# The normalisation at the end of each stage on GpSimd, item by item

### What does this kernel compute?

```python
def _layernorm(x, axis=-1, eps=1e-05):
    m = jnp.mean(x, axis=axis, keepdims=True)
    v = jnp.var(x, axis=axis, keepdims=True)
    return (x - m) / jnp.sqrt(v + eps)
...
x = _layernorm(x + _L0_attn_ref(x, ...), axis=-1)            # stage 0: linear attention
x = _layernorm(x + _L0_xattn_ref(x, ctx_768, ...), axis=-1)  # stage 1: cross attention
x = _layernorm(x + _L0_ffn_ref(x, ...), axis=-1)             # stage 2: routed experts
x = _layernorm(x + _L1_attn_ref(x, ...), axis=-1)            # stage 3: self attention
x = _layernorm(x + _L1_xattn_ref(x, ctx_768, ...), axis=-1)  # stage 4: cross attention
x = _layernorm(x + _L1_ffn_ref(x, ...), axis=-1)             # stage 5: heads and experts
```

### What was edited?

`normalise` moves from VectorE's program to GpSimd's with the same operands. GpSimd takes it up in each stage ahead of `add_row`, waiting for each item's `rstd`; VectorE goes from one item's statistics to the next item's sum, and from the last to the next stage. In the second round VectorE waits, ahead of its first write to `zs`, until the round before is normalised.

```diff
--- before.py
+++ after.py
@@ -1160,23 +1160,14 @@
                     i = v.bn_aggr(mv[:, it, t], stats[:, it, t])
                 i.then_inc(*S["var_made"].up(now))
 
-            def normalise(now, s):
-
-                for it in items:
-                    v.wait_ge(*S["rstd_made"].at(now, s * ITEMS + it + 1))
-                    if s == 0 and now.round:
-                        v.wait_ge(*S["stored"].at(now, 0))
-                    for t in tiles:
-                        i = v.tensor_scalar(xs[:, it, t], zs[:, it, t], mv[:, it, t, 0:1], rstd[:, it, t:t + 1],
-                                            ALU.subtract, ALU.mult)
-                    i.then_inc(*S["x_made"].up(now))
-
             def layernorm(now, s):
                 for it in items:
                     v.wait_ge(*S["y_made"].at(now, s * ITEMS + it + 1))
                     x_old = x_in if s == 0 else zs if s == 1 else xs
                     if s == 1:
                         v.wait_ge(*S["x_biased"].at(now, it + 1))
+                    if s == 0 and now.round:
+                        v.wait_ge(*S["x_made"].at(now, 0))
                     i = v.tensor_tensor(zs[:, it].rearrange("p t d -> p (t d)"), Y(it),
                                         x_old[:, it].rearrange("p t d -> p (t d)"), ALU.add)
                     if s == 0:
@@ -1186,7 +1177,6 @@
                         i.then_inc(*own.next())
                         v.wait_ge(*own.all())
                     variance(now, it)
-                normalise(now, s)
 
             def linear_attention(now):
                 for it in items:
@@ -1475,7 +1465,6 @@
                                                op0=ALU.mult, op1=ALU.add).then_inc(*own.next())
                     v.wait_ge(*own.all())
                     variance(now, it)
-                normalise(now, 3)
 
             def heads_and_experts(now):
                 for j in sides:
@@ -1495,7 +1484,6 @@
                     pair_of_items(now, p)
                 for it in items:
                     variance(now, it)
-                normalise(now, 5)
 
             def pair_of_items(now, p):
                 pn = now.pair(p)
@@ -1588,6 +1576,17 @@
                         pool.tensor_tensor(p, p, over(x_rs[it][:, both], 3, KV), ALU.mult
                                            ).then_inc(*S["x_norm"].up(now))
 
+            def normalise(now, s):
+
+                for it in items:
+                    pool.wait_ge(*S["rstd_made"].at(now, s * ITEMS + it + 1))
+                    if s == 0 and now.round:
+                        pool.wait_ge(*S["stored"].at(now, 0))
+                    for t in tiles:
+                        i = pool.tensor_scalar(xs[:, it, t], zs[:, it, t], mv[:, it, t, 0:1], rstd[:, it, t:t + 1],
+                                               ALU.subtract, ALU.mult)
+                    i.then_inc(*S["x_made"].up(now))
+
             def add_row(now, s, name):
 
                 for it in items:
@@ -1609,13 +1608,19 @@
 
             for r in range(ROUNDS):
                 now = Now(r)
+                normalise(now, 0)
                 add_row(now, 0, "bo")
                 cross_attention(now, 0)
+                normalise(now, 1)
                 for g in steps:
                     weigh(now, g)
+                normalise(now, 2)
                 add_row(now, 2, "s_bv")
+                normalise(now, 3)
                 cross_attention(now, 1)
+                normalise(now, 4)
                 add_row(now, 4, "m_bv")
+                normalise(now, 5)
         return S.rises()
```

### Where does the old version spend its time?

The page is one execution under the profiler, slowest core; times in us unless marked ns, Lnnn a source line. Parts: engine busy times, 40 slices in busy tenths (PEclk is TensorE's granted clock), DMA queues, the critical chain, the costliest instruction groups (busy, mean ns, idle before and its releaser), DMA issues.

```text
span 2159.1 us, 30654 instructions
## 1 busy us (share of the span) xinstructions
PE 1659.8 (77%) x12416; PEld 1250.5 (58%) x12416; DVE 1533.0 (71%) x3073; ACT 885.9 (41%) x1801; POOL 213.5 (10%) x156
## 2 busy tenths in 40 slices
PE   4577888888887666787947588888888875668786
PEld 3446777777775453444525477777777753544443
DVE  2767788878776857748377577788878759575564
ACT  4334444444443432161562334444444353313424
POOL 0230000000000220000003200000000002300000
PEclk9686999999998885898978879999999988769998
DMA  3000000000000000000000000000000000000000
GB/s 128 20 1 1 1 1 1 1 1 1 1 1 1 8 1 0 1 1 1 1 20 1 0 1 1 1 1 1 1 1 1 1 1 1 1 0 1 2 1 21
DMA packets 11341, 12.38 MB, mean 6 GB/s; under 512 B 1856, under 2 KB 10816, under 8 KB 10944
## 3 DMA queue, kind: packets, MB, share of 16 engines
q1 hardware_dynamic: 11200, 10.42, 1.6%
HBM read 8.32 MB, written 2.10 MB: 5 GB/s over the span
## 4 chain that ended last, share of the span: by engine, by line
DVE 45%; PE 37%; ACT 12%; POOL 3%; issue 2%; SPq 1%; DMA 0%; DVEq 0%
DVE arena L1521 7%; PE PS L662 6%; PE PS L696 6%; PE PS L836 5%; DVE arena L1451 3%; PE PS L864 3%; POOL arena L1588 3%; PE PS L620 3%; DVE xs L1170 3%; PE PS L547 3%; DVE arena L1266 2%; DVE stats L1156 2%; DVE arena L1278 2%; DVE arena L1427 2%; ACT arena L1028 2%
## 5 line engine op out<-in xcount | busy, mean ns | idle before, releaser
L1133 ACT ACTIVATE arena<-PS 128x512 f32<-128x512 f32 x256 | 133.4, 623 | 252.4 <-PE PS L836 252.3
L1557 DVE SCALAR_TENSOR_TENSOR arena<-PS,arena 128x128 f32<-128x128 f32 x224 | 63.6, 344 | 159.2 <-PE PS L864 159.2
L662 PE MATMUL PS<-arena 128*128 128x128 f32 (+1 forms) x1024 | 138.1, 294 | 34.5 <-DVE arena L1414 34.5
L1451 DVE SCALAR_TENSOR_TENSOR arena<-PS,consts 128x512 f32<-128x512 f32 x256 | 160.2, 678 | 4.9 <-PE PS L687 4.9
L662 PEld LDWEIGHTS PS<-arena 128*128 128x128 f32 x1024 | 134.1, 211 | 39.9 <-DVE arena L1451 39.9
L1607 POOL TENSOR_TENSOR arena<-arena 128x512 f32<-128x512 f32 x64 | 68.4, 1071 | 839.3 <-DVE arena L1368 839.3
L810 PE MATMUL PS<-arena 32*128 32x256 f32 x1024 | 99.7, 520 | 56.3 <-DVE arena L1521 45.5
L1521 DVE TENSOR_REDUCE arena<-PS 128x8 f32<-128x2048 f32 x64 | 142.1, 2286 | 0.3
L696 PE MATMUL PS<-arena 128*128 128x128 f32 (+3 forms) x1024 | 120.3, 276 | 21.2 <-DVE arena L1451 21.2
L696 PEld LDWEIGHTS PS<-arena 128*128 128x128 f32 x1024 | 116.7, 192 | 27.3 <-DVE arena L1451 27.0
L1016 ACT ACTIVATE arena<-PS 128x512 f32<-128x512 f32 x64 | 38.2, 597 | 215.1 <-PE PS L620 215.1
(11 more groups left out here) (244 smaller groups left out, 4043.4 us busy)
## 6 DMA issues: line engine op xcount, KB each, us to landing
weights<-w_pack SPq DMA_DIRECT2D x1, 3592.0 KB, 11.7
x_in<-x SPq DMA_DIRECT2D x8, 256.0 KB, 6.3
out<-xs SPq DMA_DIRECT2D x8, 256.0 KB, 2.4
consts<-const_pack SPq DMA_DIRECT2D x1, 1448.0 KB, 13.9
ctx_k<-ctx_tok SPq DMA_DIRECT2D x8, 48.0 KB, 2.3
ctx_t<-ctx_T SPq DMA_DIRECT2D x8, 48.0 KB, 2.4
wctx<-w_ctx SPq DMA_DIRECT2D x1, 192.0 KB, 11.6
bexp<-b_experts SPq DMA_DIRECT2D x1, 64.0 KB, 14.4
```

Source lines behind the costliest of these rows:

```text
L662: pe.matmul(bank(j, 0)[:, at:end], lhsT=g_A[j][:, h, b], rhs=g_s[j][:, at:end], start=True, stop=True)
L1133: act.activation(m_P[j][:, 4 * (n % 2) + h].rearrange("p k t -> p (k t)"), bank(j, h), ACT.Exp, scale=float(SD) ** -0.5).then_inc(*S[f"m_e ...
L1451: i = v.scalar_tensor_tensor(g_A[j][:, :, b], in0=bank(j, 0, 4)[:, :, b * CAP:(b + 1) * CAP], scalar=sign, in1=over(K("causal"), 1, GH), o ...
```

### How fast was the old version?

| | before |
|---|---|
| time, median of 3 runs | 2165.36 us |
| profiled execution: its own time | 2160.86 us |
| profiled execution: span | 2159.1 us |
| TensorE busy | 1659.8 us (77%) |
| VectorE busy | 1533.0 us (71%) |
| ScalarE busy | 885.9 us (41%) |
| GpSimd busy | 213.5 us (10%), 156 instructions |
| chain of work that ended last | DVE 45%; PE 37%; ACT 12%; POOL 3% |
| of it, the normalisation (L1170) | 3% |

### What did the forecast say?

It took each stage's end, where the change acts, as a serial stretch: VectorE's statistics, normalisation, TensorE's transposes, next matmuls. Two rounds of 14.7 + 4.1 us gain 37.6 us; with some given back, 2131 us, between 2117 and 2156.

### Did it help?

About level: a run takes 0.48% more time than it did.

The changed kernel takes 2174.26 us (median of 5 runs, 2172.39 to 2175.18) against 2164.09 us before (5 runs, 2160.92 to 2167.15): a ratio of 1.0048, 95% interval 1.0033 to 1.0062. It is slower by 10 us, where 34 us less were forecast.

A forecast was written before the change was run, and what follows sets the result against it.

The forecast's parts named there:

- the price of GpSimd's normalising operation: Stage ends on GpSimd: about 0.45 us for 128 columns and 1.8 us an item, keeping up with VectorE's 1.9 us.
- gain of 4.9 us: End of stage 0: last item ready at 92.15 us instead of 97.05; stages 0, 2 and 4 together 14.7 us a round.
- The forecast's own way to a loss: GpSimd takes 1 us an operation, 4 us an item; stage 0 ends 3.6 us later, six stages 2187 us; slower: chance 0.15.
- the additions that come behind: Row additions of stages 0, 2 and 4 come behind, where nothing waits at once; delaying GpSimd's next products gives some gain back.
- Stages 1 and 5, which the forecast set to nothing: Stage 1, paced by ScalarE: some half a us, left out; stage 5: nothing, four items close together, GpSimd needs 7.2 us.
- sixteen operations take 7.27 us on VectorE: Normalisation at stage ends: 7.27 us where GpSimd's 1.3 us row additions come between, 4.16 us where they don't.
- the gain forecast for stage 3: End of stage 3: VectorE goes straight on to its next statistics, 4.1 us earlier a round.

### Why the forecast of a gain turned into a loss

**The main cause: an item costs 3.1 us on GpSimd, not 1.8 us.** The kernel took 2174.3 us, 10 us more than before, where 2131 us were forecast. The forecast took the price of GpSimd's normalising operation from two products of another form, by a straight line through 512 and 1024 columns, and got 0.45 us for 128 columns. The operation, which scales by two operands a partition, took 0.79 us, so an item 3.12 us and a stage's four items 12.4 us. That is slower than VectorE hands them over (1.9 us each), and the last item of stage 0 was ready 12.6 us after the first factor, against 12.4 us before. The whole gain of 4.9 us forecast for each of the stages 0, 2 and 4 hung on this one term. The forecast's own way to a loss, an operation of 1 us, named the right term with a larger number. But it put the loss into later ends of all six stages, and those of stages 0, 2, 3 and 4 came out about level; the loss arose in stages 1 and 5 and behind stage 0, as told below.

That this term carries most of the error shows when it is mended. With one operation of 128x512 an item, 2.08 us (this kernel normalises all four tiles with the mean and factor of the first), all else as in the change, the kernel took 2134.7 us, a ratio of 0.9875 to before, although a product of VectorE behind stage 0 stood 12.0 us as in the changed kernel. With each item normalised on GpSimd by two broadcast products of 128x512, 1.04 us each and 2.16 us an item, which gives the full result, it took 2131.7 us, a ratio of 0.986; there the product no longer stood. That this meets the forecast of 2131 us is partly chance: an item still cost more than 1.8 us, stages 2 and 4 gained 3.2 and 4.3 us in the second round and not 4.9, and the heads and experts with the end of the kernel took 6.3 us more than before. Stretches of the second round, by the start times of the same instructions in the chain of waits (the first from the first transposes of the round in the timeline, at 1087.33, 1091.10 and 1069.42 us; the last to the end of the span):

| stretch, us | before | changed | two products |
|---|---|---|---|
| stage 0 and the cross attention up to its weighted sums | 126.97 | 131.55 | 124.26 |
| stage 1, routing | 50.85 | 52.43 | 50.16 |
| experts of stage 2 | 461.89 | 460.31 | 462.14 |
| end of stage 2 to the values of stage 3 | 32.38 | 31.59 | 29.14 |
| stage 3 and the cross attention | 96.68 | 96.14 | 91.90 |
| stage 4 up to the expert biases | 55.86 | 55.73 | 51.53 |
| stage 5 to the end | 247.14 | 254.55 | 253.45 |

Lines of the chains from which the table is read, first of the kernel before, then of the changed one, then of that with two products an item (start us, us, engine, output, line):

```profile
1214.30 13.82 PE PS L547 x64
1265.15 3.78 PE PS L594 x16
...
1759.42 3.57 PE PS L433 x32
...
1856.10 13.82 PE PS L547 x64
...
1911.96 7.13 PE PS L762 x8
```

```profile
1222.65 13.81 PE PS L547 x64
...
1275.08 3.78 PE PS L594 x16
...
1766.98 3.57 PE PS L433 x32
...
1863.12 13.82 PE PS L547 x64
...
1918.85 7.13 PE PS L762 x8
```

```profile
1193.68 13.81 PE PS L547 x64
1243.84 3.78 PE PS L594 x16
...
1735.12 3.57 PE PS L433 x32
...
1827.02 13.81 PE PS L547 x64
1878.55 7.13 PE PS L762 x8
```

**A term that the forecast named but sized too low: the additions that come behind.** It left some 3 us for them (37.6 us of gain, 34 us forecast), for a delay of GpSimd's own next products. They did more, and to another engine: GpSimd ran four additions and eight products of the cross attention without a pause, and VectorE's first product there stood 12.03 us in place of 0.7 to 1.75 us, so the softmax began 3.65 us later in the first round (116.28 against 112.63 us), although the stage's end had begun 0.5 us earlier. With the additions put behind the cross attention the products alternated again and the kernel took 2169.1 us, 1.0030 of before in place of 1.0048; with only a semaphore wait between the additions, 2166.6 us, 1.0019. The page "SBUF — State Buffer" of the Trainium skill, section "Summary: rules for kernel authors", says that when VectorE has two inputs in SBUF while GpSimd's instruction reads SBUF, the one that issues second is fully blocked until the first has finished. The alternation at 1.7 us agrees; a product that is kept out for some ten instructions goes beyond it, and here the trace decides.

**Stages 1 and 5, which the forecast set to nothing, lost by the same price.** In stage 1 ScalarE took up an item each 1.65 us behind VectorE, and GpSimd gives one each 3.1 us, so routing came 1.6 us later in each round (52.43 against 50.85 us). At the end of the kernel the items came 1.2 us apart; from the first statistics of stage 5 to the end of the span it took 17.0 us (2156.37 to 2173.4) in place of 11.6 us (2147.46 to 2159.1), 5.4 us more. At 1.8 us an item this end would have come out even, an estimate from the trace before: the first factor at 2149.22 us and 7.2 us for the four items make 2156.4 us, and VectorE was through at 2156.34 us. With these two stages back on VectorE the kernel took 2165.8 us, 1.0013 of before; with that and the row additions of stage 0 behind the cross attention 2159.8 us, 0.9986. So the loss of 10 us is the 8 us of these two stages and the 4 to 6 us of the standing product, less some 3 us won at the other stage ends.

**What the forecast read rightly, and drew the wrong conclusion from.** It saw that sixteen operations take 7.27 us on VectorE where GpSimd's additions come between them and 4.16 us where they don't. It then moved the operations in thought, with all the stage's risk on an unknown price, and did not ask what moving the additions would give. With the normalisation left on VectorE and the additions made to wait for all four items, the sixteen took 4.15 us everywhere and the kernel 2133.2 us, 0.987 of before: the same gain from one changed wait.

**Of the gain forecast for stage 3 little was left.** The forecast had VectorE go straight on to its next statistics, 4.1 us earlier. It went straight on, but then stood 1.58 us for the last item, and TensorE's matmuls ahead of it took 8.50 us at a granted clock of 0.85 in place of 7.39 us at 1.00 (first round). From the first sum of the stage to the next scaling on VectorE it took 16.91 us in place of 19.07, 2.2 us less. Over the stage and the cross attention 0.5 us a round were left of the 4.1 us.

### What carries over to other kernels?

A price for an engine is a price for a form of instruction: a line through one form does not give the price of another, and one run with the forms side by side costs less than a forecast that hangs on it. When two engines slow each other down, first try to take the unurgent one out of the way; moving the urgent work over is the larger change and here gave no more by itself (2131.7 us against 2133.2 us). The fastest kernel did both: normalisation by two products on GpSimd, the additions of stage 0 out of the way and stage 5 back on VectorE, 2126.9 us. An engine that works through a queue without a pause can keep another out for the whole run; in this kernel a wait between the pieces, or another place for them, gave some of the time back (2166.6 and 2169.1 us against 2174.3 us).

### What did the runs show of the hardware?

- On GpSimd an operation of two steps with operands a partition took 0.79 us at 128 columns and 2.08 us at 512, that is 0.36 us and 3.35 ns a column; with fixed numbers 0.64 us, with one step 0.60 us at 128. A product of two inputs took 1.04 us at 512. So two products were cheaper than one operation that does both steps. The page "GPSIMD Engine Reference" of the Trainium skill, section "Elementwise — side-by-side cycle accounting", gives 769 ns for 512 elements in the best case and names the two-input form the dearer one for each element; here the operation of two steps was the dearer one at 512 columns, 2.08 us against 1.04 us.
- VectorE's product stood about 12.0 us in both rounds of the four kernels in which GpSimd went from scaling operations straight into unbroken additions ahead of the cross attention, and in none in which a semaphore wait lay between the additions, the additions stood elsewhere, or products did the normalising. With pauses between the additions and nothing else added, VectorE was let in. In the four it came 0.8 us into the third addition, with the pauses 0.44 us; with two products it came 0.8 us in as well and did not stand, so neither the place nor the missing pause decides alone. What does is open: unbroken additions took turns with VectorE also where VectorE kept the normalisation.
- What a stage end gains need not show in the total. From the expert biases at the start of stage 5 to the first statistics at the end of stage 5, with the same instructions, the profiled executions took 234 to 241 us, and one kernel could differ by 3 us between its two rounds (240.6 and 237.4 us with one operation an item). In the second round it took 235.5 us before and 240.4 us with two products an item, and the granted clock was 0.93 before (1965 to 2147 us) and 0.90 there (1932 to 2119 us); 1.00 is the higher of the two levels (2.4 GHz). What made the chip grant less there was not tested.
